# A mixture-of-experts layer on one Trainium2 core: from every expert on every row to blocks of 128 rows taken from a table

## The chip, the core and the metric

The program runs on one core of one Trainium2 chip. The core has TensorE (PE, with weight loads shown apart as PEld), VectorE (DVE), ScalarE (ACT), GpSimd (POOL) and SyncE (SP, which only issues transfers here); they have queues of their own and meet by semaphores. The metric is the device time of one execution in microseconds (us).

## What is computed

Four batches of 256 rows of 128 values (1024 rows in all, eight tiles of 128 rows) pass four pairs of attention and feed-forward layers. The change concerns the first layer's cross attention, `_L1_xattn`, only as far as work is put beside it, and `_L1_ffn`, which it rebuilds. That layer is, with `LN` for a norm without weights:

```
x    = x + L1_xattn(...)
flat = LN(x).reshape(1024, 128)
probs = softmax(flat @ router_w.T)                    # 8 experts
topk_p, topk_i = top_k(probs, 2)
topk_w = topk_p / max(topk_p.sum(-1), 1e-9)
combine[row, topk_i] += topk_w                         # 1024 x 8, two entries a row
for e in 8 experts:
    out += (relu(flat @ w_fc[e].T) ** 2 @ w_proj[e].T) * combine[:, e]
out += relu(flat @ shared_fc.T) ** 2 @ shared_proj.T   # 128 -> 512 -> 128
x = x + out
```

All numbers are float32. Only two of the eight experts count for a row; the other six are multiplied by zero.

## The kernel before

The kernel has stages with a barrier of all engines between them. `attention_layers` is one stage: a stream of steps, in which `PairAttention` handles one pair of score tiles per step, for three layers after each other (the first cross attention, two local layers, and `SecondCross`, which is `_L1_xattn`: 64 pairs, two per pair of heads, 16 per batch). Each engine runs its own loop over the steps `s`. On PE a step is: turn unit `2s - 3`, `between(s, 0)`, turn unit `2s - 2`, `between(s, 1)`, values of pair `s - 3`, scores of pair `s + 1`, `between(s, 2)`. DVE masks the scores, ACT takes exponents, POOL normalises units `2s - 1` and `2s`, PE turns them by transposes, ACT and DVE copy them, PE multiplies by the values. `between(s, part)` of each layer holds the other work of the step, written out by hand: in `SecondCross` the projections of k, q and v for later heads (`projections`), their copies, the output projection (L994, one per step), the norm and transposes of a batch's context rows at the steps `ROWS = (-8, 4, 14, 30)` (`turn_rows` two steps after), and, from step `LAST = 20` of a batch on, the copy of the batch's output out of PSUM, its norm (`z_norm`) and the multiplication by `L1_g_o`. PSUM has eight banks; bank `V = 7` holds the v projection of every second step and the turned context rows.

`layer1_experts` is the next stage. It works dense: 18 groups, nine experts (shared one first) for each of two halves of 512 rows. A group is four matmuls of 512 columns into four banks (L1344), ReLU on ACT (L1385), square on DVE (`max(h, 0) * relu`, L1439), 16 matmuls of 128 columns (L1356), and four DVE instructions (L1455) that multiply by the row's share `comb` and add to `x_all`. At its head POOL adds `L1_b_o` to all of `x_all` (L1389), DVE adds the attention's output, norms the first half, PE turns it and makes the router's logits (L1285), DVE finds the top two (`dve_top2`, L1198 to L1221). The second half is done between the groups, and so is the last batch's `z_norm`, which the stream has no step left for. PE's queue there also folds weights for the next layer, and POOL's gathers the next layer's windows by eight indirect transfers (L1405).

SP loads all expert weights (`fc`, `proj`, 2.3 MB each) during the stream, as soon as the context rows of all four batches are turned (`kv_turned`).

Of the kernel before, what the change touches and what calls it, by code (L numbers as in the profile page):

```python
# [12 lines left out]
F32 = mybir.dt.float32  # L13
# [21 lines left out]
WIN = 3  # L35
STARTS = S + WIN - 1
# [16 lines left out]
class Net:  # L53

    def __init__(self, nc, es):
        self.nc, self.es = nc, es
        self.pool = [es.enter_context(nc.semaphore(f"phase_{i}")) for i in range(74)]
# [808 lines left out]

class SecondCross:
# [10 lines left out]
    ROWS = (-8, 4, 14, 30)  # L879
    LATE = (1, 3)  # L880

    def __init__(self, net, sems):
        self.net, self.m = net, net.cross1
        (self.k_ready, self.k_copied, self.q_ready, self.q_copied, self.v_ready, self.v_copied, self.o_ready, self.z_copied, self.z_var,
         self.z_seed, self.x_var, self.x_seed, self.rows_read, self.hn_ready, self.kv_turned, self.kv_copied) = sems
# [39 lines left out]
    def rows_of_batch(self, s, step):  # L925

        return self.ROWS.index(s - step) if s - step in self.ROWS else None

# [8 lines left out]
    def pe(self, nc, pe, attn, before, middle):  # L937
# [36 lines left out]
        def project_v(h):  # L974
# [3 lines left out]
            done = [b for b in range(B) if self.ROWS[b] + 2 < 2 * h - 2]  # L978
            pe.wait_ge(self.kv_copied, 2 * len(done))
            for t in range(self.KT):  # L980
# [20 lines left out]
        def between(s, part):  # L1001
# [5 lines left out]
            if part == 1 and b is not None:  # L1007
                turn_rows(b)

# [10 lines left out]
    def act(self, nc, act, link):  # L1020
# [16 lines left out]
        def between(s, part):  # L1037
# [13 lines left out]
            if part == 2 and rest == 0 and 0 <= b < B - 1:  # L1051
                self.z_norm.seed(nc, act, link, b + 1)
        return between

    def dve(self, nc, dve, link, before, middle):
# [10 lines left out]
        def between(s, part):  # L1066
# [21 lines left out]
            if part == 0 and rest == 2 and 0 <= b < B - 1:  # L1088
                z = self.z(b)
                link(self.z_norm.rows(nc, dve, link, b + 1, z, z))  # L1090
                nc.vector.tensor_tensor(z, z, net.row("L1_g_o", 0).unsqueeze(1).to_broadcast([P, NT, D]), ALU.mult)
# [3 lines left out]
def attention_layers(net):  # L1095
# [3 lines left out]
    sems = list(net.signals(74))  # L1099
# [6 lines left out]
    a, b, c = FirstCross(net, take(14)), LocalLayers(net, take(32)), SecondCross(net, take(16))  # L1106
# [28 lines left out]
    with nc.Block() as block:  # L1135
        @block.sync
        def _(sp):
            d, m = net.d, net
            sp.wait_ge(net.wf_loaded, net.wf_count)
            load_local_weights(net, sp, 1)  # L1140
# [3 lines left out]
            sp.dma_start(net.w1["o"], d["L1_xattn_Wout"].rearrange("(c p) n -> p c n", p=P)).then_inc(net.w1o_loaded, 16)  # L1144
            sp.wait_ge(c.kv_turned, B)
# [3 lines left out]
            sp.dma_start(net.router1[:], d["router1"]).then_inc(net.w1f_loaded, 16)  # L1149
# [20 lines left out]
        @block.gpsimd  # L1170
        def _(pool):
            attn.pool(nc, pool, each(nothing, b.pool(nc, pool, a), nothing), first, steps)
# [13 lines left out]

def spread(ap, n):

    return ap.unsqueeze(2).to_broadcast([P, ap.shape[1], n])  # L1190
# [67 lines left out]
def layer1_experts(net):  # L1258
    nc = net.nc
# [1142 lines left out]
```

## Time and profile before

| | |
|---|---|
| time, median of 3 runs | 1086.22 us (1084.46 to 1088.42) |
| the profiled execution: time, span | 1084.43 us, 1082.6 us |
| mean granted clock of PE, share of the full 2.4 GHz | 0.973 |
| PE, DVE, ACT, POOL busy, of the span | 968.7, 677.6, 589.8, 315.5 us |
| instructions | 20551 |

The span runs from the first to the last instruction of the program; the time has some 2 us around it. All durations in the rows come from this one execution. Matmuls are pipelined, and PE's busy time counts them from issue to a modelled end; float32 matmuls show as two records each, transposes as one. Starts in a timeline are us from the start of the span.

### The profile page before, as it was taken

Reading aid. Unit: us, or ns where it says so; the run is one execution under the profiler, and the core shown is the slowest. Engines: PE = TensorE matmul, PEld = TensorE weight load, DVE = VectorE, ACT = ScalarE, POOL = GpSimd, SP = SyncE. Lnnn points to the kernel's source line nnn. Section 1 sums busy time; section 2 is a strip of 40 time slices with the busy share of each in tenths; the row PEclk is TensorE's granted clock in tenths of the full one; section 3 lists DMA queues with packets and bytes.
Section 4 is the critical chain, followed back from the end, with each engine's and each line's share of the span. In section 5 each row is a group of like instructions: output and inputs, shape, how many; then the busy total and the mean of one; then the engine's idle time right before and its main releaser. Section 6 shows DMA issues by size and latency. Waiting matters only on the chain. (4 is left out here: it accounts for less than half of the span.)

```text
span 1082.6 us, 20551 instructions
## 1 busy us (share of the span) xinstructions
PE 968.7 (89%) x6784; PEld 712.5 (66%) x6784; DVE 677.6 (63%) x2624; ACT 589.8 (54%) x1606; POOL 315.5 (29%) x461
## 2 busy tenths in 40 slices
PE   3999997768888888899999999998999977897898
PEld 2777775535566556677777777775777765595568
DVE  2556657666676676565666655664856576986631
ACT  2777775656667676666666666663333312552321
POOL 0333336654544552123232233334000000000090
PEclk9999998889999998999999999999999998999999
DMA  8300000000000000000000600002000040000000
GB/s 282 115 2 2 1 2 1 1 20 1 1 2 1 1 2 1 1 2 2 2 2 2 251 2 2 2 2 60 1 1 1 2 175 1 1 1 23 1 1 21
DMA packets 15550, 26.74 MB, mean 25 GB/s; under 512 B 2347, under 2 KB 12630, under 8 KB 14678
## 3 DMA queue, kind: packets, MB, share of 16 engines
q1 hardware_dynamic: 14934, 23.85, 6.3%
q0 software_dynamic: 512, 1.58, 0.6%
q8 instruction: 56, 0.92, 0.4%
q14 instruction: 48, 0.39, 0.1%
HBM read 24.90 MB, written 0.52 MB: 23 GB/s over the span
## 5 line engine op out<-in xcount | busy, mean ns | idle before, releaser
L309 POOL TENSOR_SCALAR arena<-arena,recip 128x256 f32<-128x256 f32 (+3 forms) x384 | 199.3, 532 | 435.8 <-DVE recip L272 435.7
L244 ACT ACTIVATE arena<-arena,negmax 128x256 f32<-128x256 f32 (+3 forms) x384 | 208.4, 544 | 74.0 <-DVE negmax L289 73.2
L201 PE MATMUL ps<-ident,arena 128*128 128x128 f32 x960 | 152.9, 281 | 15.7 <-DVE arena L264 12.3
L201 PEld LDWEIGHTS ps<-ident,arena 128*128 128x128 f32 x960 | 113.5, 143 | 67.4 <-issue 55.8
L289 DVE CUSTOM_DVE_ANT_0 arena<-ps,kmask_all 128x512 f32<-128x512 f32 x128 | 87.9, 690 | 92.6 <-PE ps L189 91.3
L189 PE MATMUL ps<-arena 64*128 64x256 f32 (+2 forms) x768 | 99.5, 378 | 4.2 <-DVE negmax L289 3.6
L213 PE MATMUL ps<-arena 128*64 128x128 f32 (+1 forms) x1280 | 99.0, 293 | 0.0
L213 PEld LDWEIGHTS ps<-arena 128*64 128x64 f32 x1280 | 70.7, 137 | 32.4 <-issue 26.6
L289 DVE CUSTOM_DVE_ANT_0 arena<-ps,mask 128x256 f32<-128x256 f32 x128 | 48.7, 421 | 66.3 <-PE ps L189 44.9
L264 DVE COPY arena<-ps 128x512 f32<-128x512 f32 (+1 forms) x128 | 83.4, 651 | 3.1 <-PE ps L201 3.0
L1385 ACT ACTIVATE arena<-ps 128x512 f32<-128x512 f32 x72 | 42.9, 597 | 67.9 <-PE ps L1344 67.9
L189 PEld LDWEIGHTS ps<-arena 64*128 64x128 f32 x768 | 61.3, 187 | 25.0 <-issue 16.3
L253 ACT COPY arena<-ps 128x128 f32<-128x128 f32 (+1 forms) x96 | 28.7, 299 | 85.3 <-PE ps L213 85.0
L264 ACT COPY arena<-ps 128x512 f32<-128x512 f32 (+1 forms) x128 | 72.2, 564 | 1.1 <-PE ps L201 1.1
L1356 PEld LDWEIGHTS ps<-experts,arena 128*128 128x128 f32 x576 | 67.0, 192 | 8.1 <-issue 7.9
L244 ACT ACTIVATION_READ_ACCUMULATOR arena<-arena,negmax 128x1 f32 x384 | 71.9, 187 | 0.0
L1356 PE MATMUL ps<-experts,arena 128*128 128x128 f32 x576 | 67.1, 275 | 0.0
L1344 PE MATMUL ps<-arena,experts 128*128 128x512 f32 x144 | 64.8, 594 | 0.0
L1439 DVE SCALAR_TENSOR_TENSOR arena<-ps,arena 128x512 f32<-128x512 f32 x72 | 48.8, 690 | 17.4 <-ACT arena L1385 16.2
L1228 PE MATMUL ps<-iota,ident 128*128 128x256 f32 x180 | 46.5, 402 | 12.7 <-PEq L70 8.2
L2027 POOL TENSOR_SCALAR arena<-arena,cols 128x1024 f32<-128x1024 f32 x8 | 25.2, 3168 | 106.2 <-ACT arena L2009 106.2
L1722 POOL TENSOR_TENSOR x_all<-x_all,rows 128x1024 f32<-128x1024 f32 x1 | 2.4, 2352 | 170.0 <-DVE arena L101 170.0
(319 smaller groups left out, 1825.9 us busy)
## 6 DMA issues: line engine op xcount, KB each, us to landing
experts<-in_fc SPq DMA_DIRECT2D x1, 2304.0 KB, 10.2
experts<-in_proj SPq DMA_DIRECT2D x1, 2304.0 KB, 13.9
experts<-in_inter SPq DMA_DIRECT2D x1, 2048.0 KB, 10.4
experts<-in_output SPq DMA_DIRECT2D x1, 2048.0 KB, 15.8
arena<-in_L_ffn_wqkv SPq DMA_DIRECT2D x2, 768.0 KB
rows<-in_rows SPq DMA_DIRECT2D x1, 1090.0 KB, 6.5
arena<-in_L_xattn_Wkv SPq DMA_DIRECT2D x1, 1024.0 KB, 8.5
arena<-in_L_ffn_w SPq DMA_DIRECT2D x2, 341.0 KB
```

Source lines behind the costliest of these rows:

```text
L189: done = nc.tensor.matmul(self.net.ps[:, self.score_bank + j, kind.cols[i] + a:kind.cols[i] + b], kind.qT(where, j, qt), kind.kT(where, j, ...
L201: last = nc.tensor.transpose(net.ps[:, self.turn_bank + u % 2, dst:dst + P], net.probs[:, u % 4, src:src + P], net.ident[:])
L213: last = nc.tensor.matmul(net.ps[DH * j:DH * (j + 1), self.out_bank, q:q + n], kind.v(where, j, k), net.probsT[:, (2 * s + j) % 4, at:at + ...
L244: nc.scalar.activation(x, x, ACT.Exp, bias=net.negmax[:, u % 4, i:i + 1], scale=-1.0, accum_out=net.sums[:, u % 4, i:i + 1]).then_inc(self ...
L264: copy(net.probsT[:, u % 4, 0:width], net.ps[:, self.turn_bank + u % 2, 0:width]).then_inc(copied, 1)
L289: nc.vector.tensor_tensor_reduce(out=net.probs[:, u % 4, c], in0=net.ps[:, self.score_bank + u % 2, c], in1=kind.mask(where)[:, c], scale= ...
L309: nc.gpsimd.tensor_scalar(x, x, net.recip[:, u % 4, i:i + 1], 1.0, ALU.mult, ALU.mult).then_inc(self.normed, 1)
L1228: nc.tensor.matmul(net.ps[:, bank, 0:S], net.ident[:], net.iota[:], start=True, stop=True)
L1344: nc.tensor.matmul(net.ps[:, c, :], net.fc[:, e, c * P:(c + 1) * P], zT[:, j * BANK:(j + 1) * BANK], start=True, stop=True).then_inc(fc_re ...
L1356: last = nc.tensor.matmul(net.ps[:, 4 + v % 2, t * P:(t + 1) * P], hid[:, v % 2, c, t * P:(t + 1) * P], net.proj[:, e, c, :], start=c == 0 ...
L1385: nc.scalar.activation(relu[:, i % 4, :], net.ps[:, i % 4, :], ACT.Relu).then_inc(relu_ready, 1)
L1439: nc.vector.scalar_tensor_tensor(hid[:, g % 2, c, :], net.ps[:, c, :], 0.0, relu[:, c, :], ALU.max, ALU.mult).then_inc(hid_ready, 1)
```

## The change

The expert stage no longer runs all experts on all rows. For each row and each of its two experts a copy of the normed row (128 values, its share, and a home number: 130 words) is scattered by POOL into a table in device memory, `slot_table`, in which each of the 8 experts owns 1024 rows; 1024 blank ones follow for blocks that nobody needs. `place` is the rank of the row among those of its expert, found by matmuls of the 0/1 mask with a strictly triangular matrix `before` and with ones, on top of the running count `base`. The table is first filled with blank rows (home number 4096, out of bounds).

DVE works out a map for `NS = (2*1024 + 8*127) // 128 = 23` blocks: block i starts at table row `tile_rows[i]` and belongs to the expert whose weights start at column `tile_weights[i]`. SP loads the block's 128 rows and its expert's `fc` (256 KB) at addresses from registers (`value_load`), PE turns the rows, multiplies by `fc`, ACT and DVE take the square of the ReLU, PE multiplies by `proj` at a register's offset, ACT scales each row by its share, and POOL scatters the result to `slot_returns` by home number, with bounds. At the end SP reads the returns in four loads and DVE adds them to `x_all`. The shared expert stays dense, two groups, at the head of the stage.

For batches 0 to 2 the norm of the rows, the logits, the top two, the ranks and the scatters are pieces of `SecondCross.between` at steps 2 to 15 after the batch's `LAST` (class `Slots`); the last batch's are in the stage. `L1_b_o` is added batch by batch by POOL in the stream. The `ROWS` step of batch 3 goes from 30 to 34. SP fills the table at the start of the stream.

```diff
+CAP1 = B * S
+NS = (2 * B * S + NE1 * (P - 1)) // P
...
+class Slots:
...
+    def pe_turn(self, nc, pe, b, bank):
+        pe.wait_ge(self.rows_ready, self.n(b))
+        for t in range(NT):
+            last = nc.tensor.transpose(net.ps[:, bank, t * P:(t + 1) * P], self.z(b)[:, t, :], net.ident[:])
+        last.then_inc(self.turned, 1)
...
+    def pe_places(self, nc, pe, b, bank):
+        net, mask = self.net, self.r["mask"][:, self.tiles(b), :]
...
+        nc.tensor.matmul(view(0, 1), self.m["before1"], mask[:, 0:1, :], start=True, stop=True)
+        nc.tensor.matmul(view(1, NT + 1), net.ones[:], mask[:, 0, :].unsqueeze(1).to_broadcast([P, NT, NE1]), start=True, stop=False)
+        nc.tensor.matmul(view(1, 2), self.m["before1"], mask[:, 1:2, :], start=False, stop=False)
+        nc.tensor.matmul(view(2, 3), net.ones[:], mask[:, 1:2, :], start=False, stop=True).then_inc(self.places_ready, 1)
...
+    def dve_place(self, nc, dve, link, b, bank):
...
+    def dve_slots(self, nc, link, b):
...
+    def pool_scatter(self, nc, pool, b, t, c):
+        pool.wait_ge(self.net.table_ready, 16)
+        pool.wait_ge(self.slots_ready, self.n(b))
+        pool.wait_ge(self.copied, self.n(b))
+        nc.gpsimd.indirect_dma_start(out=self.net.table, out_offset=bass.IndirectOffsetOnAxis(ap=self.m["slots"][:, c, b * NT + t:b * NT + t + 1], axis=0),
+                                     in_=self.m["zx"][:, c, b * NT + t, :], in_offset=None).then_inc(self.net.scattered, 16)
...
 class SecondCross:
-    ROWS = (-8, 4, 14, 30)
+    ROWS = (-8, 4, 14, 34)
+    BIAS = (2, 10, 18, 38)
+    TURN, LOGITS, PLACES = 6, 8, 12
...
+            for signal, step in ((slots.columns_ready, self.TURN), (slots.exp_in, self.LOGITS), (slots.places_read, self.PLACES)):
+                if self.past(at, step):
+                    pe.wait_ge(signal, self.past(at, step))
...
+            for piece, step in ((self.slots.pe_turn, self.TURN), (self.slots.pe_logits, self.LOGITS), (self.slots.pe_places, self.PLACES)):
+                b = self.routed(s, step)
+                if part == 1 and b is not None:
+                    pe.wait_ge(self.v_copied, self.v_issued)
...
+                    piece(nc, pe, b, self.V)
...
+            for t in range(NT):
+                b = self.routed(s, 14 + t)
+                if b is not None:
+                    self.slots.pool_scatter(nc, pool, b, t, part // 2)
...
 def attention_layers(net):
             sp.wait_ge(net.wf_loaded, net.wf_count)
+            n = net.table.shape[0] // P
+            sp.dma_start(net.table.rearrange("(p n) w -> p n w", p=P), net.blank[:].unsqueeze(1).to_broadcast([P, n, D + 2])).then_inc(net.table_ready, 16)
             load_local_weights(net, sp, 1)
...
 def layer1_experts(net):
...
         def _(sp):
+            sp.wait_ge(map_ready, 1)
+            sp.wait_ge(net.scattered, 16 * 2 * T)
+            for i in range(NS):
+                first = nc.sync.value_load(tile_rows[0:1, i:i + 1], min_val=0, max_val=NE1 * CAP1 + (NE1 - 1) * P)
+                sp.dma_start(tiles[:, i, :], net.table[bass.ds(first, P), :]).then_inc(tile_loaded[i], 16)
+                weights = nc.sync.value_load(tile_weights[0:1, i:i + 1], min_val=0, max_val=(NE1 - 1) * FF)
+                if i >= RING:
+                    sp.wait_ge(h_ready, i - RING + 1)
+                sp.dma_start(wfi[:, i % RING, :], net.d["fc"].rearrange("p e f -> p (e f)")[:, bass.ds(weights, FF)]).then_inc(tile_loaded[i], 16)
+            sp.wait_ge(net.returned, 16 * NS)
...
+                    sp.dma_start(yin[:, c, ts, :], returned[:, c, ts, :]).then_inc(net.back_loaded[j], 16)
...
         def _(pe):
...
+            for i in range(NS + 2):
+                if i == 0:
+                    pe_turn_tile(pe, 0)
+                if i < NS:
+                    weights = nc.tensor.value_load(tile_weights[0:1, i:i + 1], min_val=0, max_val=(NE1 - 1) * FF)
+                    pe.wait_ge(zT_copied, i + 1)
+                    if i >= 2:
+                        pe.wait_ge(h_squared, i - 1)
                     for c in range(4):
+                        last = nc.tensor.matmul(net.ps[:, i % 2, c * P:(c + 1) * P], wfi[:, i % RING, c * P:(c + 1) * P], zTi[:, i % 2, :],
+                                                start=True, stop=True)
+                    last.then_inc(h_ready, 1)
+                if i + 1 < NS:
+                    pe_turn_tile(pe, i + 1)
+                if i >= 2:
+                    v = i - 2
+                    pe.wait_ge(h_squared, v + 1)
...
+                    for c in range(4):
+                        last = nc.tensor.matmul(net.ps[:, OUT + v % 2, 0:D], hT[:, v % 3, c * P:(c + 1) * P],
+                                                proj[:, c * D:][:, bass.ds(held[v % 3], D)], start=c == 0, stop=c == 3)
+                    last.then_inc(y_ready, 1)
+                if i < NS:
+                    held[i % 3] = weights
...
         def _(pool):
...
+            for i in range(NS):
+                pool.wait_ge(tile_loaded[i], 32)
+                pool.wait_ge(y_copied, i + 1)
+                nc.gpsimd.indirect_dma_start(out=net.back, out_offset=bass.IndirectOffsetOnAxis(ap=tiles[:, i, D + 1:D + 2].bitcast(U32), axis=0),
+                                             in_=ys[:, i, :], in_offset=None, bounds_check=2 * T * P - 1, oob_is_err=False).then_inc(net.returned, 16)
+            pool.wait_ge(net.returned, 16 * NS)
```

## Rows read from the trace of the kernel before

**Rows 1.** Busy times by stage: window, its length, PE, PEld, DVE, ACT, POOL, clock, DMA.

```profile
700.00:720.00 20.00, 20.00 (x188) 15.19 (x186) 11.25 (x35) 12.71 (x34) 6.47 (x10) 1.00 0.00 1
...
746.50:876.50 130.00, 127.76 (x734) 93.15 (x734) 81.62 (x232) 44.43 (x79) 4.35 (x5) 1.00 0.04 11
```

**Rows 2.** Groups by line, expert stage: busy us, mean ns, idle before.

```profile
L1356 PE MATMUL ps<-experts,arena 128*128 128x128 f32 x576 | 67.1, 275 | 0.0
L1344 PE MATMUL ps<-arena,experts 128*128 128x512 f32 x144 | 64.8, 594 | 0.0
L1439 DVE SCALAR_TENSOR_TENSOR arena<-ps,arena 128x512 f32<-128x512 f32 x72 | 48.8, 690 | 17.4 <-ACT arena L1385 16.2
L1385 ACT ACTIVATE arena<-ps 128x512 f32<-128x512 f32 x72 | 42.9, 597 | 67.9 <-PE ps L1344 67.9
```

**Rows 3.** Timeline, edges of the expert stage: start, duration, engine, line, operation.

```profile
737.41 0.38 SPq L1318 DMA_DIRECT2D ptr_i<-in_ptr  x1
...
742.13 1.17 POOL L1405 DMA_INDIRECT arena<-in_windows,arena  x1 [0.29 <-POOL arena L1402]
...
747.37 0.95 POOL L1405 DMA_INDIRECT arena<-in_windows,arena  x1 [0.30 <-issue]
...
876.49 0.33 SPq L1484 DMA_DIRECT2D experts<-in_res_in  x1
```

**Rows 4.** Timeline, logits, a norm of two tiles and the top two.

```profile
745.65 1.06 PE L1285 MATMUL ps<-router,arena 128*128 128x8 f32 x8 [0.67 <-ACT arena L1291]
...
754.95 0.48 DVE L77 BATCH_NORM_STATS2 stats<-z_padded 128x6 f32<-128x128 f32 x2
...
756.18 0.20 ACT L88 ACTIVATE seed<-lnv 128x2 f32<-128x2 f32 x1
...
757.89 0.18 DVE L1198 TENSOR_REDUCE r_mx<-ps 128x4 f32<-128x32 f32 x1
...
761.04 0.29 DVE L1216 TENSOR_TENSOR r_eq<-iota,r_idxf 128x32 f32<-128x32 f32 x2
...
764.40 0.15 DVE L94 SCALAR_TENSOR_TENSOR nwt<-seed 128x2 f32<-128x2 f32 x1
...
765.62 0.43 DVE L1304 TENSOR_TENSOR z_padded<-z_padded,rows 128x256 f32<-128x256 f32 x1
```

**Rows 5.** Timeline of the stream: output projections, one per step, and pieces beside them.

```profile
524.65 0.39 PE L994 MATMUL ps<-arena 128*128 128x128 f32 x2
...
525.51 1.13 PE L981 MATMUL ps<-arena,kv_in 128*128 128x128 f32 x8 [0.48 <-ACT kv_in L1034]
...
530.02 0.39 PE L994 MATMUL ps<-arena 128*128 128x128 f32 x2
...
534.22 0.39 PE L994 MATMUL ps<-arena 128*128 128x128 f32 x2
...
538.88 0.39 PE L994 MATMUL ps<-arena 128*128 128x128 f32 x2
...
540.92 0.49 DVE L327 BATCH_NORM_STATS2 stats<-z_padded 128x6 f32<-128x128 f32 x2
...
543.08 0.39 PE L994 MATMUL ps<-arena 128*128 128x128 f32 x2
...
553.71 1.36 POOL L309 TENSOR_SCALAR arena<-arena,recip 128x512 f32<-128x512 f32 x2 [1.27 <-DVE recip L272]
```

**Rows 6.** Transfers by line: KB each, median us from issue to landing.

```profile
arena<-in_windows,arena POOLq DMA_INDIRECT x8, 3.8
experts<-in_res_in SPq DMA_DIRECT2D x1, 256.0 KB, 2.6
ptr_i<-in_ptr SPq DMA_DIRECT2D x1, 4.0 KB, 1.9
```

**Rows 7.** Timeline of PE in the next stage: the same 16 matmuls twice.

```profile
906.27 3.60 PE L1518 MATMUL ps<-arena 128*128 128x128 f32 x16 [1.74 <-ACT arena L1540]
...
912.32 2.00 PE L1518 MATMUL ps<-arena 128*128 128x128 f32 x16
```

More of the change, by code:

```diff
@@ L927, in rows_of_batch, with routed, past @@
         return self.ROWS.index(s - step) if s - step in self.ROWS else None
+    def routed(self, s, step):
+        b, rest = divmod(s - self.LAST - step, self.PER)
+        return b if rest == 0 and 0 <= b < B - 1 else None
+    def past(self, s, step):
+        return len([b for b in range(B - 1) if self.LAST + b * self.PER + step < s])
     def wait_emptied(self, pe):
@@ L1171, in _ @@
         def _(pool):
-            attn.pool(nc, pool, each(nothing, b.pool(nc, pool, a), nothing), first, steps)
+            attn.pool(nc, pool, each(nothing, b.pool(nc, pool, a), c.pool(nc, pool, a)), first, steps)
         @block.vector
@@ new lines, in layer1_experts, with pe_shared @@
+    proj = net.proj.rearrange("p e c d -> p (e c d)")
+    FOLD, ROUTE, SHARED, OUT, RING = 5, 6, (4, 7), 2, 8
+    LAST = B - 1
+    r = net.small
+    z_norm = RowNorm(net, 16, z_var, z_seed)
+    def pe_shared(pe, j, cs):
+        for c in cs:
+            i = 4 * j + c
+            if i >= 4:
+                pe.wait_ge(relu_ready, i - 3)
+            nc.tensor.matmul(net.ps[:, c, :], net.fc[:, NE1, c * P:(c + 1) * P], zT[:, j * BANK:(j + 1) * BANK],
+                             start=True, stop=True).then_inc(fc_ready, 1)
@@ new lines, in _ @@
+            slots.dve_mark(nc, link, LAST)
+            slots.dve_label(nc, LAST)
+            slots.dve_place(nc, dve, link, LAST, ROUTE)
+            slots.dve_slots(nc, link, LAST)
+            dve.wait_ge(slots.places_read, 1)
+            blocks()
+            for j in range(halves):
+                dve.wait_ge(proj_ready, j + 1)
+                x = net.x_all[:, half_tiles(j), :]
+                nc.vector.tensor_tensor(x, net.ps[:, SHARED[j], :].rearrange("p (t d) -> p t d", d=D), x, ALU.add).then_inc(added, 1)
@@ L1460, in layer1_experts @@
+            relations(dve)
+            dve.wait_ge(added, halves)
+            for j in range(halves):
+                ts = half_tiles(j)
+                x = net.x_all[:, ts, :]
+                dve.wait_ge(net.back_loaded[j], 32)
+                for c in range(2):
+                    link(nc.vector.tensor_tensor(x, x, yin[:, c, ts, :], ALU.add))
     net.end_phase()
```

451 lines of the change are left out of this document (305 added, 146 removed).

## The prediction

> **What bounds the kernel now.** I read the busy times by stage first. In the last part of the attention stream PE is busy 20.00 of 20 us, and in the expert loop 127.76 of 130; DVE has a third free in both, ACT and POOL more [rows 1]. So both stretches that the change touches are bound by PE, at a granted clock of 1.00 (2.4 GHz). Second, the groups by line in the expert stage. L1344 and L1356, the two matmuls of every expert on every row, have 144 and 576 records of 0.45 us (64.8 / 144) and 0.117 us (67.1 / 576) of PE time each; the DVE and ACT work per 512 columns, 0.69 and 0.60 us, hides behind them [rows 2]. There are 18 groups (9 experts, shared one included, by 2 halves of 512 rows), so a group costs about 7.1 us (127.76 / 18). Third, the timeline at the edges of the stage: its first instruction starts at 737.41, the next stage's at 876.49, so it lasts 139.1 us [rows 3]. This stage is where the gain must come from; the stream before it is where the cost goes.
>
> **The expert stage after the change.** It drops 16 of 18 dense groups (8 experts by 2 halves, some 114 us of PE) and puts 23 blocks of 128 rows in their place. It has four terms.
>
> *A, until the first block can start.* The dense shared expert (2 groups, 14 us) no longer matters for length, because a serial chain for the last batch runs beside it. The chain: a norm of two tiles takes 1.4 us to the end of the seed (754.95 to 756.38) and 1.2 more (764.40 to 765.6), 2.6 in all, and happens twice; the multiply by L1_g_o and the residual add take 0.5 each [rows 4]: 6.2 us. Turn, copy and logits took 2.4 us for four tiles; two need about 1.7. Reducing the logits to the marked top two takes 3.4 (757.89 to 761.3) [rows 4]: 11.3. The ranks are four small matmuls, 8 records like the logits' 8 in 1.06 us [rows 4], then label, place and slots, about a dozen DVE instructions of 0.16 to 0.19: 14.3 us. POOL then issues 4 scatters; gathers of the same count of rows follow each other by 1.25 us (8 of them from 742.13, the fifth at 747.37) and land 3.8 us after issue [rows 3, 6]: the last lands at 14.3 + 4.0 + 3.8 = 22.1. SP then reads two registers, at v each, issues two loads at 0.4 each [rows 3], and a load of 256 KB lands in 2.6 [rows 6]; 0.9 for transpose, copy and semaphores. Meanwhile SP stands at its wait for all scatters, with nothing else behind it but these loads; behind POOL's scatters stand the 8 window gathers (10 us), done before the first block's output. A = 26.4 + 2v.
>
> *B, the blocks.* PE does 16 matmul records of 0.117 us and a transpose, 2.0 us, plus 0.1 of waits: 2.1. ACT (0.60 + 0.27) and DVE (0.69 + 0.3) stay below it, POOL's scatter (1.25) too. New is v, what a register loaded from memory and the addresses made from it cost an in-order engine: PE loads one per block, SP two. Nothing in this trace does that. From below, it can't gain anything, so 0 is the lower end; from above, the smallest transfer, a 4 KB load, takes 1.9 us to land, semaphore included [rows 6], while the smallest engine instructions take 0.15 [rows 4]. It resembles both, so I take the middle, v = 0.95. PE then needs 3.05 us a block and SP 2v + 0.8 = 2.7. B = 23 (2.1 + v) = 70.2, and from v = 1.3 on SP's two loads are the longer.
>
> *C, the end.* Relu, square and second matmul of the last block 1.7, its copy 0.5, its scatter 3.8 to landing, four loads issued at 0.4 and landed in 1.9, two adds of 0.7: 11.0 us in which PE has nothing.
>
> *D, the clock.* PE will idle a few us before the loop and about a third of it. Where PE idled 1.74 us at 906.27, sixteen matmuls took 3.60 us; the same sixteen took 2.00 at 912.32 [rows 7]. I allow 2 us.
>
> Sum 26.4 + 48.3 + 11.0 + 2.0 + 25v = 87.7 + 25v = 111.5 us against 139.1: a gain of 27.6.
>
> The Trainium skill, "DMA: Bandwidth & Descriptors", section on latency and other measured facts, gives a register load a floor of about 0.6 us; by it the stage would take an estimated 102.7 us, 9 less than I take. No row here shows such a load.
>
> **The attention stream.** Pieces for batches 0 to 2 are added. PE's share per batch: two transposes (0.25), logits 4 records (0.5), ranks 8 (1.0), and 0.15 of waits: 1.9, so 5.7 for three, all paid, since PE has no idle time there [rows 1]. Bank V is now also read by these pieces, and the next v projection waits for their readers. The nearest row is the turned context: at step 524.65 the projection waits 0.48 us for ACT, and that step takes 5.37 instead of 4.66 [rows 5]. ACT's copy here is one of 256 columns instead of two, and the compares come before DVE's own next turn, so I take 1.5 in all (bounds 0 and 9 x 0.7 = 6.3; the extra semaphore waits of the later v projections are inside it).
>
> DVE's pieces come to some 8 us per batch. They are costed at almost nothing, 0.7 in all: in the step from 538.88 to 543.08 DVE already does 1.4 us of extra statistics (from 540.92) and the step still takes 4.20 [rows 5], as the others of its parity do. What hides them is that masks, copies and turns run a step or more ahead of their users; without that cover the price is 3 x 8 = 24 us. POOL's four scatters per batch stand between the normalisations, two in a step: 2.5 us beside 1.36 of normalising in 4.4 [rows 5]. POOL normalises units 2s - 1 and 2s in step s, PE turns 2s - 3 and 2s - 2, so the delayed ones have half a step to spare: 0. The last batch's four fall in the drain, when no pairs are left; slots come at about the end of the stream and POOL needs 5 us after them, of which I put 2.1 behind the end of PE's drain, before the barrier. ROWS of batch 3 from 30 to 34 delays SP's loads of the expert weights by four steps, some 17 us, with about 30 steps left: 0. Filling the table (9216 rows of 520 B, 4.8 MB) goes into SP's queue ahead of layer 1's local weights, Wq and Wkv, whose users come after the first layer's 32 pairs and the local layer 0: 0, unless the fill outlasts those. The add of L1_b_o on POOL (2.35 us of the stage's head) becomes four short ones under the stream; its saving is in A.
>
> Stream: 5.7 + 1.5 + 0.7 + 2.1 = 10.0 us.
>
> **Sum.** The profiled execution took 1084.4 us. 1084.4 - 139.1 + 111.5 + 10.0 = 1066.8. The runs' median lies 1.8 above the profiled execution, so I forecast 1068 (rounded down from 1068.6).
>
> **Rivals.**
> *Cheap register loads (v under 0.3).* For it: an engine instruction on a few elements takes 0.16. Against it: an in-order queue must wait for memory. Stage 88 to 95, time 1045 to 1052.
> *Dear register loads, the other side.* If a load takes the time of a whole small transfer, SP's two per block set the pace: at v = 1.9 a block costs 4.6 us, the stage 26.4 + 3.8 + 106 + 13 = 149, the time about 1106. The stage then decides from the v at which 26.4 + 2v + 23 (2v + 0.8) + 13 + 10 equals 139.1: v = 1.48. Between 1.3 and 1.48 it is about no change.
> *The half clock.* In the loop PE works two thirds of the time in bursts of 1 us between waits. If the clock stays at 1.2 GHz all through, the block's 16 matmuls cost 1.6 us more each time ([rows 7]: 3.60 against 2.00), 37 us less the 2 allowed: 1103. Against it: in the stage as it is, and in the late stretches with PE partly idle, the half clock holds only for single stretches such as the one at 906.27. The Trainium skill, "TensorE: Matmul & The Clock Gate", section on HAM oscillation, says that short bursts of matmuls with a wait for data between can return the array to half speed each time; rows 7 agree that it falls after a wait, and show it returning.
> *The pieces are not hidden.* DVE's 24 us and 6.3 of bank V waits are paid in full: 1068 + 23 + 5 = 1096, slower. It decides from about 18 us of them on. Against it: the step from 538.88.
>
> **Chances.** Forecast (1052 to 1083) 0.53; cheap loads 0.23; dear loads 0.10, a third of that near no change; half clock 0.06; pieces not hidden 0.08, a half of it near no change. A measurement of this kernel tells about 0.3%, 3 us, from no change. Faster 0.76, same 0.07, slower 0.17. The likeliest case's own range is 1052 to 1083; the range for eight in ten reaches down to v = 0 with the stream at its PE cost alone (1040) and up to 1098, into the dear cases.
>
> **What would show it.** In the profile after: a stage of about 111 us; first weights landing some 27 us into it, with PE idle before; blocks 3.0 us apart, with PE waiting for its own register load and not for a transfer, DVE or ACT; 11 us without matmuls at the end; steps of the stream unchanged but for those with a turn, logits or ranks, 0.3 to 1.1 longer. The forecast is wrong if the block's pitch is under 2.4 or over 4, if the clock in the loop is near 0.5, or if the stream's ordinary steps grow.

## The result and the profile after

The changed kernel takes 1048.15 us (median of 4 runs, 1047.34 to 1049.07) against 1085.38 us for the kernel before (median of 4, 1084.46 to 1088.42): a ratio of 0.9653, 95% interval 0.963 to 0.9675. It is 37.2 us faster, where 17 to 18 were forecast; the sign is as forecast, the gain more than double.

The profiled execution of after has a span of 1045.6 us, that of before 1082.6. The 37.0 us between them, cut at the ends of the stages (last instruction of one to first of the next), are:

| stretch | before | after | change | forecast |
|---|---|---|---|---|
| all up to the last instruction of the local layers | 465.65 | 465.93 | +0.3 | 0 |
| from there to the end of the stream's last copy | 270.68 | 275.07 | +4.4 | +7.9 |
| from that copy to the first instruction of the expert stage | 1.10 | 5.98 | +4.9 | +2.1 |
| expert stage | 139.04 | 94.13 | -44.9 | -27.6 |
| all later stages | 206.12 | 204.45 | -1.7 | 0 |

The later stages are the same code, and lie between 203.9 and 207.0 in the runs below, so the last line is no effect of the change. The time lies below the range of the forecast's likeliest case (1052 to 1083) and inside its range for eight in ten (1040 to 1098). The expert stage is what the forecast missed.

The busy times by stage come first, as in [rows 1] (window, its length, PE, PEld, DVE, ACT, POOL with counts, granted clock, DMA share, GB/s):

```profile
747.00:775.00 28.00, 22.33 (x103) 14.71 (x103) 13.05 (x67) 11.87 (x26) 10.10 (x16) 0.80 0.17 43
775.00:784.00 9.00, 8.20 (x35) 7.32 (x36) 2.83 (x6) 1.79 (x3) 2.88 (x4) 0.51 0.96 288
784.00:822.50 38.50, 37.19 (x318) 35.80 (x316) 17.55 (x37) 17.75 (x38) 17.73 (x18) 1.00 0.63 174
825.20:841.00 15.80, 2.62 (x24) 2.42 (x22) 4.74 (x17) 1.66 (x4) 3.81 (x4) 0.70 0.24 67
```

The block loop (775 to 825) begins with 9 us at half clock, 1.2 GHz, after PE stood idle for 3.34 us; it then runs at full clock with PE busy 37.2 of 38.5 us. So PE does not stand and wait for its register in each block, which the forecast had it do. The timeline of the loop, with PE and SP's queue (SPq), shows the pitch:

```profile
784.08 1.06 PE L1600 MATMUL ps<-arena 128*128 128x128 f32 x8
784.97 0.27 PE L1546 MATMUL ps<-ident,arena 128*128 128x128 f32 x1
785.01 0.33 SPq L1556 DMA_DIRECT2D arena<-slot_table  x1
...
785.98 1.06 PE L1600 MATMUL ps<-arena 128*128 128x128 f32 x8
786.08 0.33 SPq L1560 DMA_DIRECT2D arena<-in_fc  x1
786.87 0.27 PE L1546 MATMUL ps<-ident,arena 128*128 128x128 f32 x1
787.17 0.39 SPq L1556 DMA_DIRECT2D arena<-slot_table  x1
```

PE's blocks are 1.90 us apart (784.08 to 785.98), the forecast was 3.05. SP needs 2.16 us for the same block (785.01 to 787.17): two issues of 0.33 us, 1.07 and 1.09 apart, so 0.75 us for each load of a register with its address. Over the 23 blocks the transposes run from 774.15 to 822.49, 2.20 us a block: 2.91, 2.73, 2.67 and 2.51 at first, then 1.90 seven times, then 1.90 mixed with steps of 2.1 to 2.7. The steps at first are PE at half clock, those of 1.90 are PE alone, using up the lead that SP has built meanwhile, and in the last ones PE waits at times for a transfer; the runs below show that SP's pitch is behind these.

```profile
L1595 PEldq TENSOR_LOAD <-arena x23: 297/302/490, 774.2 to 823.1; - x23
L1557 SPq TENSOR_LOAD <-arena x23: 262/269/287, 769.8 to 818.6; - x23
```

TensorE's 23 loads lie inside the loop. In the block at 788 us one runs from 788.27, with its register operations and range check, to 788.96, while the matmuls on PE follow each other every 0.11 us without a gap.

The edges of the stage, to set beside [rows 3] (start, duration, engine, line, operation, idle before):

```profile
739.04 1.04 POOL L1036 DMA_INDIRECT slot_table<-arena  x1 [4.63 <-DVE arena L1030]
...
740.57 0.42 DVE L1269 COPY z_padded<-ps 128x256 f32<-128x256 f32 x1 [2.30 <-PE ps L1181]
...
742.92 0.96 POOL L1036 DMA_INDIRECT slot_table<-arena  x1 [0.30 <-issue]
...
747.00 1.19 PE L1529 MATMUL ps<-arena,experts 128*128 128x512 f32 x1 [6.47 <-PEq L72]
...
769.35 0.36 SPq L1556 DMA_DIRECT2D arena<-slot_table  x1
...
774.15 0.45 PE L1546 MATMUL ps<-ident,arena 128*128 128x128 f32 x1 [3.34 <-DMA arena<-in_fc]
775.03 1.22 PE L1600 MATMUL ps<-arena 128*128 128x128 f32 x4 [0.43 <-DVE arena L1744]
...
829.82 0.98 POOL L1679 DMA_INDIRECT slot_returns<-arena  x1 [0.30 <-issue]
831.95 2.04 SPq L1566 DMA_DIRECT2D arena<-slot_returns  x4
835.80 1.42 DVE L1758 TENSOR_TENSOR x_all<-x_all,arena 128x512 f32<-128x512 f32 x2 [7.94 <-DMA arena<-slot_returns]
838.36 1.42 DVE L1758 TENSOR_TENSOR x_all<-x_all,arena 128x512 f32<-128x512 f32 x2 [1.15 <-DMA arena<-slot_returns]
...
841.14 0.36 SPq L1783 DMA_DIRECT2D experts<-in_res_in  x1
```

The stream's last copy ends at 740.99, but POOL issues the third batch's scatters until 743.9, and nothing runs behind the barrier before 746.97. What the barrier waits for is POOL's DRAIN, 5.34 us from 740.5 to 745.85; those of the other engines there take 0.54 us at most:

```profile
L1378 POOLq DRAIN  x1: 5344/5344/5344, 740.5 to 740.5; - x1
```

The first block's matmuls start 28.1 us into the stage. At the end, 16.0 us pass between the last block's `fc` matmuls (their end at 825.1) and the next stage.

In the stream the output projections, one per step, answer to [rows 5]; the pieces of batch 0 stand between them:

```profile
565.74 0.39 PE L1181 MATMUL ps<-arena 128*128 128x128 f32 x2
567.26 0.38 PE L909 MATMUL ps<-ident,arena 128*128 128x128 f32 x2
570.15 0.39 PE L1181 MATMUL ps<-arena 128*128 128x128 f32 x2
574.89 0.39 PE L1181 MATMUL ps<-arena 128*128 128x128 f32 x2
576.41 0.51 PE L916 MATMUL ps<-router,arena 128*128 128x8 f32 x4
579.43 0.39 PE L1181 MATMUL ps<-arena 128*128 128x128 f32 x2
584.09 0.39 PE L1181 MATMUL ps<-arena 128*128 128x128 f32 x2
588.29 0.39 PE L1181 MATMUL ps<-arena 128*128 128x128 f32 x2
592.95 0.39 PE L1181 MATMUL ps<-arena 128*128 128x128 f32 x2
...
597.94 0.39 PE L1181 MATMUL ps<-arena 128*128 128x128 f32 x2
```

Ordinary steps keep 4.20 and 4.66 (584.09 to 588.29, 579.43 to 584.09). The steps with the turn (4.41), with the copy of its columns (4.73), with the logits (4.54) and with the ranks (4.99) are 0.21, 0.07, 0.34 and 0.79 longer: 1.4 us a batch, where 1.9 and a third of 1.5 were forecast. Transfers by line, beside [rows 6]: block weights land 2.9 us after issue. The 4.8 MB fill of the table, issued at 25.8 us, lands 37.2 us later, and the stretch in which it lies, up to the end of the local layers, is 0.3 us longer than before.

```profile
arena<-in_fc SPq DMA_DIRECT2D x23, 256.0 KB, 2.9
slot_table<-blank SPq DMA_DIRECT2D x1, 4680.0 KB, 37.2
```

### The profile page after: what moved, and what is told of

Its sections match the earlier page's. It is cut to its first block and busy times, and to the rows that moved or that the text cites. A ratio compares the mean times of both kernels' runs of the same rounds, so it can differ in the third digit from the quotient of the medians.

```text
span 1045.6 us, 20690 instructions
## 1 busy us (share of the span) xinstructions
PE 912.1 (87%) x6553; PEld 682.4 (65%) x6553; DVE 649.5 (62%) x2631; ACT 580.4 (56%) x1608; POOL 355.2 (34%) x503
## 5 line engine op out<-in xcount | busy, mean ns | idle before, releaser
L1471 PE MATMUL ps<-iota,ident 128*128 128x256 f32 x166 | 45.4, 425 | 22.4 <-PEq L72 19.4
L1471 PEld LDWEIGHTS ps<-iota,ident 128*128 128x128 f32 x166 | 33.7, 213 | 31.2 <-issue 20.3
L754 POOL TENSOR_TENSOR experts<-arena,sin_t 128x512 f32<-128x512 f32 x32 | 40.2, 1280 | 18.3 <-ACT arena L701 18.3
L291 DVE CUSTOM_DVE_ANT_0 arena<-ps,band,rnorm 128x128 f32<-128x128 f32 (+1 forms) x128 | 41.3, 376 | 3.2 <-PE ps L191 2.4
L274 DVE RECIPROCAL recip<-sums 128x2 f32<-128x2 f32 (+1 forms) x256 | 39.2, 156 | 5.5 <-ACT arena L246 3.2
L596 PE MATMUL ps<-arena 128*128 128x512 f32 x64 | 31.6, 615 | 8.5 <-DVE arena L792 7.4
L191 PE MATMUL ps<-experts 64*128 64x256 f32 x256 | 37.2, 410 | 1.3 <-DVE negmax L291 1.3
## 6 DMA issues: line engine op xcount, KB each, us to landing
slot_table<-blank SPq DMA_DIRECT2D x1, 4680.0 KB, 37.2
```

Source lines behind the costliest of these rows:

```text
L191: done = nc.tensor.matmul(self.net.ps[:, self.score_bank + j, kind.cols[i] + a:kind.cols[i] + b], kind.qT(where, j, qt), kind.kT(where, j, ...
L274: nc.vector.reciprocal(net.recip[:, u % 4, 0:ns], net.sums[:, u % 4, 0:ns]).then_inc(self.inverted, 1)
L291: nc.vector.tensor_tensor_reduce(out=net.probs[:, u % 4, c], in0=net.ps[:, self.score_bank + u % 2, c], in1=kind.mask(where)[:, c], scale= ...
L596: last = nc.tensor.matmul(net.ps[:, FRONT + part, :], m["hT"][:, i % 2, t * P:(t + 1) * P], self.weights(i)["qkv"][:, part * BANK:(part + ...
L754: last = nc.gpsimd.tensor_tensor(y[:, :, :, a:a + 32], x[:, :, :, b:b + 32], sin[:, :, a:a + 32].unsqueeze(2).to_broadcast([P, 2, H8, 32]) ...
L1471: nc.tensor.matmul(net.ps[:, bank, 0:S], net.ident[:], net.iota[:], start=True, stop=True)
```

## The experiments

Three theories stood against each other. **Theory 1.** A register load costs about what was assumed, but TensorE pays nothing for it: it runs while matmuls already queued are still being worked off. The loop's mean is then set by SyncE's two loads a block, with TensorE's 1.90 us close below. **Theory 2**, the forecast's own: each engine pays the load on top of its work, and something else made the stage short. **Theory 3:** TensorE's matmuls alone set the loop; SyncE has slack.

Each run was timed against the kernel before on the chip of that run, where this took 1084.0 to 1086.3 us (medians); differences of 1 us between runs can be the chip's. Lengths from the traces, cut as in the table above (loop: first to last of the 23 transposes):

| run | time, median us | ratio, 95% interval | stream | barrier | stage | loop |
|---|---|---|---|---|---|---|
| the changed kernel | 1048.15 | 0.963 to 0.9675 | 275.07 | 5.98 | 94.13 | 48.34 |
| no load on TensorE | 1048.81 | 0.9632 to 0.9664 | 275.06 | 5.88 | 94.05 | 49.20 |
| two loads on TensorE | 1052.18 | 0.9672 to 0.9704 | 275.06 | 5.86 | 96.63 | 51.12 |
| four loads on TensorE | 1078.97, one run | - | 275.06 | 5.89 | 124.16 | 77.33 |
| one load on SyncE | 1045.10 | 0.9607 to 0.9639 | 275.06 | 5.87 | 89.59 | 44.77 |
| three loads on SyncE | 1061.03, one run | - | 275.06 | 5.87 | 106.48 | 60.18 |
| weights first | 1046.92 | 0.9629 to 0.9665 | 275.07 | 6.03 | 92.65 | 46.40 |
| scatters in the stage | 1041.10 | 0.9571 to 0.9615 | 275.05 | 1.16 | 94.40 | 49.06 |
| no pieces | 1038.12 | 0.9540 to 0.9603 | 270.69 | 1.16 | 93.07 | 48.65 |
| windows first | 1049.08 | 0.9645 to 0.9685 | 275.06 | 5.87 | 95.42 | 50.49 |
| warm loop | 1048.88 | 0.9639 to 0.9706 | 275.07 | 5.87 | 93.13 | 48.41 |
| all together | 1036.61 | 0.9527 to 0.9579 | 275.06 | 1.17 | 88.56 | 43.92 |
| all, warmer | 1041.27 | 0.9569 to 0.9616 | 275.07 | 1.16 | 88.09 | 42.86 |

The stretch ahead of the stream, which no edit touches, ended between 465.1 and 469.3 us in these profiled executions; so lengths of stages are compared below rather than points of time.

**TensorE's load left out.**

```diff
-                    weights = nc.tensor.value_load(tile_weights[0:1, i:i + 1], min_val=0, max_val=(NE1 - 1) * FF)
+                    weights = FF * (i * NE1 // NS)
...
-                                                proj[:, c * D:][:, bass.ds(held[v % 3], D)], start=c == 0, stop=c == 3)
+                                                proj[:, c * D + held[v % 3]:c * D + held[v % 3] + D], start=c == 0, stop=c == 3)
```

> TensorE's register load of each block is left out: the second matmul of block i takes a constant expert, so the values of layer 1's routed experts are not the reference's. Theory 1 (TensorE's load runs in its sequencer while the queued matmuls of the block before still run, so TensorE pays nothing for it): no change, within 1 us; first to last transpose of the loop stays at 48.3 us. Theory 2 (as predicted: an in-order TensorE pays the load in each block): the loop loses 23 loads of 0.74 to 0.95 us, 17 to 22 us less.

Measured: stage 94.05 against 94.13, time 1048.81 against 1048.15. The steps that PE alone sets take 1.90 us with the load and without it, so the load costs TensorE nothing; theory 2, which needs 17 us less, falls.

**Twice and four times** (`range(4)` in the second run).

```diff
-                    weights = nc.tensor.value_load(tile_weights[0:1, i:i + 1], min_val=0, max_val=(NE1 - 1) * FF)
+                    for _ in range(2):
+                        weights = nc.tensor.value_load(tile_weights[0:1, i:i + 1], min_val=0, max_val=(NE1 - 1) * FF)
```

> TensorE loads its register twice in each block. Theory 1 (hidden behind queued matmuls): two loads of 0.74 us take 1.5 us of the sequencer, less than the 1.90 us of matmuls in a block, so no change, at most 2 us more. Theory 2 (TensorE pays each load): 23 more loads of 0.74 to 0.95 us, 17 to 22 us more.

> TensorE loads its register four times in each block. Theory 1 (hidden up to the length of the matmuls): four loads of 0.74 us are 2.96 us, more than the 1.90 us of matmuls and the 2.15 us of SyncE's issues, so the loop's pitch becomes about 3.0 us and the kernel about 18 us longer ((3.0 - 2.16) x 22). Theory 2 (TensorE pays each load on top of its matmuls): 3 x 23 loads more, 51 to 66 us longer.

Measured: 4.0 us more with two loads (stage 2.5), 30.8 with four (stage 30.0). In the timeline of PE with two loads the blocks are 2.19 us apart:

```profile
801.72 1.13 PE L1601 MATMUL ps<-arena 128*128 128x128 f32 x8
...
803.91 1.13 PE L1601 MATMUL ps<-arena 128*128 128x128 f32 x8
```

With four they are 3.60 and 3.64 apart here (3.5 over the loop), and PE idles 1.4 to 1.5 us ahead of each block, in two of these three with no other engine to blame ("issue"):

```profile
800.45 1.13 PE L1601 MATMUL ps<-arena 128*128 128x128 f32 x8 [1.36 <-DVE arena L1751]
...
804.05 1.13 PE L1601 MATMUL ps<-arena 128*128 128x128 f32 x8 [1.47 <-issue]
...
807.69 1.13 PE L1601 MATMUL ps<-arena 128*128 128x128 f32 x8 [1.50 <-issue]
```

From 2.21 us (the typical step with two) to 3.5 with two loads more: 0.65 us a load, and 0.9 us that the sequencer's other instructions take besides (2.21 - 2 x 0.65). The trace shows the same without this sum: with four, loads that follow each other start 0.65 us apart (median), the four of the second block above run from 801.20 to 803.89 us, and its matmuls start behind them at 804.05. One load makes 1.55 us, under the 1.90 of matmuls: hidden, with 0.35 to spare. Two make 2.2, close to SyncE's 2.16, four 3.5: the longer of the streams counts, not their sum. Theory 1's numbers, 2 us at most for two loads and 18 for four, were too small, because it left out the 0.9. The Trainium skill, "Perfetto Trace Analysis", section on the sequencer loop, says that the sequencer pushes engine instructions into a queue and executes control instructions itself. These three runs agree, with 0, 2.5 and 30 us on the stage. The Trainium skill, "DMA: Bandwidth & Descriptors", section on latency and other measured facts, gives a register load a floor of about 0.6 us. Here the whole of it took 0.65 us, and 0.54 below, but the TENSOR_LOAD instruction alone 0.30 and 0.27, with register operations and the range check behind it; the measurement decides.

**SyncE: one load, and three.**

```diff
-                weights = nc.sync.value_load(tile_weights[0:1, i:i + 1], min_val=0, max_val=(NE1 - 1) * FF)
+                weights = FF * (i * NE1 // NS)
...
-                sp.dma_start(wfi[:, i % RING, :], net.d["fc"].rearrange("p e f -> p (e f)")[:, bass.ds(weights, FF)]).then_inc(tile_loaded[i], 16)
+                sp.dma_start(wfi[:, i % RING, :], net.d["fc"].rearrange("p e f -> p (e f)")[:, weights:weights + FF]).then_inc(tile_loaded[i], 16)
```

```diff
+                for _ in range(2):
                     weights = nc.sync.value_load(tile_weights[0:1, i:i + 1], min_val=0, max_val=(NE1 - 1) * FF)
```

> SyncE's register load for the weights' address is left out: block i fetches the fc weights of a constant expert, so the values of the routed experts are not the reference's; the transfers stay as many and as large. Theory 1 (SyncE's two loads, 2.15 us a block, set the loop's mean of 2.16 us, and TensorE's 1.90 us only part of it): SyncE's pitch falls to 1.4 us, the loop follows TensorE (four steps of 2.7 us at half clock, 18 of 1.90 = 45 us in place of 48.3), 3 us less. Theory 3 (TensorE's matmuls set the loop and SyncE has slack): within 1 us of no change.

> SyncE loads the register of the weights' address twice in each block, three loads in all. Theory 1 (SyncE's loads set the loop, 0.74 us each): pitch 2.15 + 0.74 = 2.9 us, the loop 22 x 0.74 = 16 us longer, and so the kernel. Theory 3 (SyncE has slack behind TensorE): at most a few us longer.

Measured with one: the loop takes 44.8 us, four steps of 2.6 to 2.7 and then 1.90 to the end without exception; 3.05 us less in time. With three, SP's queue shows the added load as 0.54 us (1.62 from rows to weights in place of 1.07):

```profile
799.68 0.33 SPq L1556 DMA_DIRECT2D arena<-slot_table  x1
801.30 0.33 SPq L1561 DMA_DIRECT2D arena<-in_fc  x1
802.38 0.33 SPq L1556 DMA_DIRECT2D arena<-slot_table  x1
```

The loop is 11.8 us longer (22 x 0.54), the time 12.9. Both as theory 1 has it, the second with a smaller price of a load. Theory 3 falls with the 3 us of the first run: SyncE, not TensorE, sets the later part of the loop.

**Weights of four blocks ahead of the wait for the scatters.**

```diff
+            for i in range(4):
+                load_weights(i)
             sp.wait_ge(net.scattered, 16 * 2 * T)
             for i in range(NS):
...
+                if i + 4 < NS:
+                    load_weights(i + 4)
```

> SyncE issues the fc weights of the first four blocks ahead of its wait for the scatters, and from then on the table rows of block i with the weights of block i + 4. Theory 1 (SyncE's 2.15 us a block set the loop): four issues of 1.08 us leave the loop, 1.1 us at the first block and up to 3.3 us behind it where TensorE's 45 us become the bound, so 3 to 4 us less. Theory 3 (TensorE sets the loop): the 1.1 us at the first block alone.

Measured: 1.2 us less in time, the intervals overlap, and the kernel before was 1.4 us faster on this chip than in the result above: no gain is shown. The 1.1 us that theory 3 gave is not what happened: the loop is 1.9 us shorter, but the first block starts 1 us later in the stage (first transpose 28.2 us behind the stage's first instruction in place of 27.2). SP comes from the fourth weights to the rows without a wait for the scatters, so the first rows are issued 23.4 us into the stage in place of 22.4, and PE now waits for these rows, not for the weights.

**The third batch's scatters moved into the stage.**

```diff
-                if b is not None:
+                if b is not None and b < B - 2:
                     self.slots.pool_scatter(nc, pool, b, t, part // 2)
...
         def _(pool):
+            for t in range(NT):
+                for c in range(2):
+                    slots.scatter(nc, LAST - 1, t, c)
```

> The four scatters of the third batch are issued at the start of layer 1's experts instead of at the end of the attention stream. Theory 1 (the barrier at the end of the stream waits for GpSimd, whose last scatter starts 742.92 and whose drain lasts to 746): the stage starts 1.1 us after the last copy (740.99), near 742.1, so 4 to 5 us less, and a little more where TensorE, idle for a shorter time, keeps its clock. Theory 2 (as predicted, a drain of 2.1 us): 2 us less. Rival: the scatters only move, and the first block's table read comes as much later: no change.

Measured: 7.05 us less in time (interval of the ratio 0.9571 to 0.9615, below that of the changed kernel), and 4.8 of it are the barrier in the trace. The other 2 are not seen in it: the profiled execution was the longest of this run's four, 1044.97 us, and on this chip the kernel before was 1.4 us faster than in the result. The edge now reads

```profile
743.12 0.42 DVE L1272 COPY z_padded<-ps 128x256 f32<-128x256 f32 x1 [2.29 <-PE ps L1184]
...
744.74 3.67 PE L1532 MATMUL ps<-arena,experts 128*128 128x512 f32 x8 [1.66 <-PEq L72]
...
745.37 1.04 POOL L1039 DMA_INDIRECT slot_table<-arena  x1 [8.40 <-issue]
```

PE idles 1.66 us instead of 6.47 and starts the stage with eight records in 3.67 us, at a granted clock of 1.00. In the changed kernel the same eight took 6.66 us, at 0.50 up to 753. The stage keeps its length: the scatters fit into POOL's idle time there.

**The stream without its pieces.**

```diff
     def routed(self, s, step):
-        b, rest = divmod(s - self.LAST - step, self.PER)
-        return b if rest == 0 and 0 <= b < B - 1 else None
+        return None
...
```

> The pieces of the first three batches (norm, routing, ranks, scatters) are left out of the attention stream, and nothing takes their place: the stage works with the last batch's rows alone in the table, all 23 blocks still run (further blocks read blank rows), and the sums at its end read rows of the same size from another tensor, so the output is not the reference's. Theory 1 (by the steps of the trace: 1.3 to 1.5 us a batch on TensorE's order, 4.5 in all, and 5 us of barrier behind GpSimd's last scatters): 9 to 10 us less. Theory 2 (as predicted: 5.7 on TensorE, 1.5 of waits for the bank, 0.7 on VectorE, 2.1 of drain): 10 us less, but with the last copy of the stream 7.9 us earlier rather than 4.5.

Measured: 10.0 us less, of which 4.4 in the stream (270.69, the length before the change) and 4.8 at the barrier. POOL's DRAIN ends at 731.7 us here, ahead of the last copy. The 4.4 us are what the steps above add up to (3 x 1.4), and the ranks' eight records take 0.89 us (594.47 to 595.36) in a step that is 0.79 longer. So the pieces cost no more than their matmuls, and nothing is left for VectorE or for waits for bank V.

**Window gathers first, and a warm loop.**

```diff
         def _(pool):
-            for t in range(NT):
-                for c in range(2):
-                    slots.pool_scatter(nc, pool, LAST, t, c)
             at = r["ptr"]
...
                                              in_offset=bass.IndirectOffsetOnAxis(ap=index[:, t:t + 1], axis=0)).then_inc(net.windows_loaded, 16)
+            for t in range(NT):
+                for c in range(2):
+                    slots.pool_scatter(nc, pool, LAST, t, c)
```

```diff
             pe.wait_ge(relu_ready, 4 * halves)
+            keep_busy(nc, net, 3, 8)
```

> GpSimd's pointer arithmetic and eight gathers of windows run ahead of the last batch's scatters instead of behind them. Theory 1 (the gathers crowd the loop's first loads: DMA share 0.9 to 1.0 from 773 to 783 us, table rows landing in 3.8 us): the first block's rows land 1 to 2 us earlier and the first four blocks run with the loads ahead of them, 2 to 3 us less. Rival: GpSimd is busy until 759.5 or, if its start is later than thought, past 761.2, when the last batch's slots are ready; then the last scatters and the first block come later by as much, 0 to 4 us more.

> TensorE runs eight matmuls of 256 columns that nothing reads while it waits for the first block's rows. Theory 1 (SyncE's loads set the loop's mean of 2.15 us, and the slow start at half clock only lets SyncE's lead grow): the clock is full from the first block on, the first four blocks take 1.9 to 2.2 us each, and the last block starts no earlier: within 1 us of no change. Theory 3 (TensorE sets the loop): four blocks at 1.90 in place of 2.7 us, 3 us less.

Measured: no change in either. With the gathers out of the way the first transpose comes 0.6 us earlier in the stage, but SyncE still needs its 23 pairs of issues, and the loop is 2.2 us longer, more than the start gained. Two of SyncE's issues took 0.60 and 1.27 us here, in place of 0.33; whether they are the cause is open. The warm run has the expected time, but not by the expected way: PE had to wait 2.34 us for the second block's weights, the clock was 0.60 in the ten us from 776, and the first four steps took 4.60, 2.73, 2.67 and 2.80 us. So it doesn't show what a full clock there is worth.

```profile
776.33 0.33 PE L1546 MATMUL ps<-ident,arena 128*128 128x128 f32 x1 [1.38 <-DMA arena<-in_fc]
777.20 1.39 PE L1601 MATMUL ps<-arena 128*128 128x128 f32 x8 [0.54 <-DVE arena L1745]
780.93 0.47 PE L1546 MATMUL ps<-ident,arena 128*128 128x128 f32 x1 [2.34 <-DMA arena<-in_fc]
```

**Everything together:** the third batch's scatters in the stage, six of the gathers first, eight matmuls of warming, the weights' address worked out on SP from the row's register, and half of the returns read through ACT's queue.

```diff
-                weights = nc.sync.value_load(tile_weights[0:1, i:i + 1], min_val=0, max_val=(NE1 - 1) * FF)
+                weights = first // CAP1 * FF
...
-                for c in range(2):
-                    sp.dma_start(yin[:, c, ts, :], returned[:, c, ts, :])
+                sp.dma_start(yin[:, 0, ts, :], returned[:, 0, ts, :])
...
+                act.dma_start(yin[:, 1, ts, :], returned[:, 1, ts, :])
```

> Third batch's scatters in the stage; six of eight window gathers ahead of the last batch's scatters; the weights' address worked out from the table row's register (row // rows per expert x width) in place of a second load on SyncE; eight matmuls of warming before the loop; the returns read through SyncE's and ScalarE's queues, half each. Theory 1: 5 (barrier) + 3 (SyncE's load) + 3 (half clock at the loop's start, which counts once SyncE no longer sets the pace) + 1 (returns) = 12 us less than the changed kernel, about 1036. Theory 3 (TensorE alone sets the loop, SyncE's load is worth nothing): 9 us less. If the register arithmetic costs SyncE as much as a load, the 3 + 3 us are not had: 6 us less.

Measured: 1036.61 us, 11.5 less than the changed kernel and 47.7 less than the kernel before on its chip: ratio 0.9553, interval 0.9527 to 0.9579. This version is faster than both. The barrier gives 4.8 us, the stage 5.6, of which the loop 4.4. SP's pitch is 1.67 us, since the arithmetic on the register costs less than a load (0.56 us from rows to weights, in place of 1.07):

```profile
790.65 0.33 SPq L1559 DMA_DIRECT2D arena<-slot_table  x1
791.21 0.33 SPq L1563 DMA_DIRECT2D arena<-in_fc  x1
792.32 0.33 SPq L1559 DMA_DIRECT2D arena<-slot_table  x1
```

The loop takes 43.9 us, all steps at 1.90 but the first three. That the time is the expected one is in part luck: the 3 us expected from the clock were not had. The half clock is still there, in the second of these windows of the same run:

```profile
764.00:771.00 7.00, 4.56 (x25) 3.71 (x24) 0.69 (x1) 0.00 (x0) 2.00 (x3) 1.00 0.51 142
771.00:780.00 9.00, 7.70 (x39) 6.80 (x39) 3.05 (x7) 1.92 (x4) 0.00 (x0) 0.62 0.71 198
```

**Warmer.**

```diff
-            keep_busy(nc, net, 3, 8)
+            keep_busy(nc, net, 3, 13)
...
+                if i < 2:
+                    keep_busy(nc, net, 3, 2)
```

> As the run with everything together, with thirteen matmuls of warming ahead of the loop in place of eight (their 3.6 us end 2.4 us before the first block's rows, and the first blocks still run at half clock), and two such matmuls in each of the first two blocks, in the place of the second matmuls that these do not have yet. If the idle 2.4 us and the thin first blocks are what the clock falls by, the first four blocks take 1.9 us each in place of 2.6: 2 to 3 us less than that run, near 1034. If the clock falls all the same, the added matmuls lengthen the first two blocks: 0 to 3 us more, near 1038.

Measured in the trace: the clock stays full through the loop's start, and the first four steps take 1.85 to 1.90 us.

```profile
764.00:771.00 7.00, 6.55 (x35) 5.53 (x33) 0.69 (x1) 0.00 (x0) 2.01 (x3) 1.00 0.56 142
771.00:780.00 9.00, 8.47 (x67) 8.08 (x68) 4.23 (x9) 3.12 (x6) 1.03 (x1) 1.00 0.65 175
```

But three later steps take 2.1 to 2.4 us, so the loop is only 1.1 us shorter, and the times are no better: 1041.27 us, from 1035.87 to 1043.00, on another chip than the run before it. The ratios' intervals (0.9569 to 0.9616 against 0.9527 to 0.9579) overlap. Whether the warming is worth anything in the end stays open; that the clock kept its full level with it is shown by the one trace.

## Why the prediction was wrong

**The step that failed is term B: "what a register loaded from memory and the addresses made from it cost an in-order engine ... PE then needs 3.05 us a block".** Its 70.2 us, with the 2 us of D for the clock, stand against 50.1 us from the first block's start (775.03) to the end of the last block's `fc` matmuls (825.1). The price v was not the main error: SP's measured 2.16 us is 2v + 0.8 with v = 0.68, and the forecast's own formula with that v still gives a stage of 104.7 us (87.7 + 25 x 0.68), 10.6 more than measured, although the end (C) took 5 us longer than forecast. What failed is the plus sign in 2.1 + v. On TensorE the load runs beside queued matmuls, so it costs the larger of 1.90 and 0.9 + 0.65 a load, not the sum; no load, one, two and four loads show that. The pitch, 2.20 us, is under the 2.4 below which the prediction called itself wrong. On SyncE there is no such cover, since its queue does nothing but load and issue: there v is paid in full, twice a block.

**The rival of cheap loads had the time (1045 to 1052) by a condition that isn't met.** It needs v under 0.3; a load costs 0.54 to 0.75 with what belongs to it. That a load costs its time and is hidden all the same was none of the four.

**Term A held:** 28.1 us to the first block, forecast 26.4 + 2 x 0.95 = 28.3.

**Term C was short by 5 us:** 16.0 against 11.0. From the end of the last block's `fc` matmuls the last output's copy ends after 3.1 us (828.22), the last scatter is issued 1.6 later, since POOL issues the last three 1.28 apart, the reads start after 2.1, the first two halves are there after 3.9, the adds with a wait of 1.15 take 4.0 because there are four, not the two that were counted, and the barrier takes 1.4.

**Term D** put 2 us on the clock: the first four steps are 3.2 us longer than 4 x 1.90. How much of that reaches the end of the loop is not shown by a run; in the timeline SP's lead grows meanwhile, and the seven steps of 1.90 behind use it up.

**The stream's sum held, 9.3 us against 10.0, by two errors that cancel.** TensorE's pieces cost 4.4 where pieces, bank waits and VectorE were put at 7.9; POOL's last scatters cost 4.9 at the barrier where 2.1 were allowed. That VectorE's 8 us a batch are hidden, that the table's fill and the moved ROWS cost nothing, was right: ordinary steps did not grow, and without the pieces the stream has its old length (270.69).

**The rivals on the other side** did not come: SP's pitch stayed at 2.16 (dear loads need 4.6 at v = 1.9), the clock was full for all but the first four blocks of the loop, and VectorE's part of the pieces was hidden.

## What to carry to other kernels

In a loop whose matmuls are queued ahead, as here, what the sequencer executes by itself is not added to the engine's time; set the sequencer's own sum per iteration beside the engine's, and take the larger. On the queue that issues transfers there is nothing to hide behind, so the second register there is the one to save, here by arithmetic on the first. And what the last engine still issues ahead of a barrier was paid by all here, 4.8 us for four scatters: work whose reader stands far behind the barrier belongs on its far side.

## What was not expected of the hardware

- A load of a register from memory with its register operations and range check took 0.65 us on TensorE and 0.54 on SyncE, the TENSOR_LOAD alone 0.30 and 0.27; division and multiplication of a register with the rest of the address left 0.56 us from the start of one issue of 0.33 to the next.
- Between POOL's last scatter at the end of the stream (start 742.92) and the first instruction behind the barrier 4.1 us passed, most of them in POOL's DRAIN, which ended 2.0 us after that scatter's end; without scatters there, 1.2 us passed from the end of the last copy.
- SP's issues of a transfer took 0.33 us in the loop, but in six of the thirteen profiled executions one to three of 46 took 1.0 to 1.8 us, the most in the warmer run; in the changed kernel's none did. What holds them was not tried.
